# A decoder layer on eight cores: the expert FFN in plain fp32, the causal mask ahead of the scores, and new orders of work

### What is the reference?

```python
x = layernorm(x + own_attention(x))        # causal; q = x W_UQ, c = x W_DKV, k = c W_UK, v = c W_UV, then W_O
x = layernorm(x + cross_attention(x, ctx)) # 512 keys, no mask
probs = softmax(x @ Wg); top_w, top_i = top_k(probs, 2); top_w /= sum(top_w) + 1e-8
h = square(relu(einsum('td,edh->teh', x, W1)))
y = einsum('teh,ehd->ted', h, W2)
x = layernorm(x + einsum('te,ted->td', combine, y))   # combine: top_w at the chosen experts, else 0
```

### What was edited?

- FFN: sixteen items, one expert and one tile each; `hidden` is one fp32 matmul for each half of the hidden width in place of three fp32r products. The high and low parts of `W1` and of the tokens, and the GpSimd, ScalarE and VectorE instructions that made them, are gone. Four buffers of `relu` and `sq` in place of three, three banks for `expert_out` in place of two. Items 0 to 7 are squared by VectorE, 8 to 15 by ScalarE.
- Mask: `put_mask` writes the mask into the score banks, and the own scores are added to it; before, the mask was added after the scores.
- The orders on TensorE, ScalarE, VectorE and GpSimd are rewritten, and GpSimd's waits are laid out anew.

```diff
-    def __init__(self, e, tiles):
-        self.e, self.tiles = e, tiles
-        self.width = len(tiles) * P
-        self.rows = slice(tiles[0] * P, tiles[0] * P + self.width)
-
-
-EARLY = 5
-ITEMS = ([Item(e, (0,)) for e in range(EARLY)] + [Item(e, (0, 1)) for e in range(EARLY, E)]
-         + [Item(e, (1,)) for e in range(EARLY)])
-BOTH = EARLY
-for n, i in enumerate(ITEMS):
-    i.n = n
-    i.combined = sum(len(b.tiles) for b in ITEMS[:n + 1])
-for i in ITEMS:
-    i.by_act = i.n >= BOTH
-    i.squares = sum(b.by_act == i.by_act for b in ITEMS[:i.n + 1])
+    def __init__(self, n):
+        self.n, self.e, self.t = n, n % E, n // E
+        self.rows = slice(self.t * P, (self.t + 1) * P)
+        self.squared_by = SQUARED_BY[n]
+        self.squares = SQUARED_BY[:n + 1].count(self.squared_by)
+
+
+SQUARED_BY = "vvvvvvvvaaaaaaaa"
+ITEMS = [Item(n) for n in range(QT * E)]
+RELU_BUFS = 4
...
-        ps_expert = (ps_score[:, 3, :], ps_key[:, 0, :])
+        ps_expert = (ps_score[:, 3, :], ps_key[:, 0, :], ps_key[:, 1, :])
...
+            def square(n):
+                nonlocal whole
+                i = ITEMS[n]
+                pool.wait_ge(relu_done, n + 1)
+                if n >= RELU_BUFS:
+                    pool.wait_ge(y_full, n - RELU_BUFS + 1)
+                after_spreads()
+                h = relu[:, n % RELU_BUFS, :]
+                pool.tensor_tensor(sq[:, n % RELU_BUFS, :], h, h, ALU.mult).then_inc(squared[i.squared_by], 1)
+                whole = squared[i.squared_by], i.squares
...
             spread_cross(cross[3])
-            pool.wait_ge(q_spread_done, G * 2 * NG)
-            split_w1(0)
             layer_norm(1)
-            split_w1(1)
-            pool.wait_ge(w1_lo_done, 2)
...
+            def put_mask(u):
+
+                if u.n:
+                    pe.wait_ge(max_read, u.n)
+                else:
+                    pe.wait_ge(const_set, 3)
+                for g in range(G):
+                    mm(ps_score[:, g, u.keys - P:u.keys], ident16[:, :], mask16[:, :], start=True, stop=False,
+                       skip_group_check=True)
 
             def scores_by_query(u):
 
@@ -407,16 +419,12 @@
                     pe.wait_ge(kc_stacked, NG)
                 else:
                     pe.wait_ge(k_stacked, u.batches)
-                if u.n:
+                if u.cross:
                     pe.wait_ge(max_read, u.n)
-                else:
-                    pe.wait_ge(const_set, 3)
                 for g in range(G):
                     r = head_rows(g)
-                    last = mm(ps_score[:, g, 0:u.keys], q[r, u.j, u.q], k[r, u.j, 0:u.keys], start=True, stop=u.cross)
-                if not u.cross:
-                    for g in range(G):
-                        last = mm(ps_score[:, g, u.keys - P:u.keys], ident16[:, :], mask16[:, :], start=False, stop=True)
+                    last = mm(ps_score[:, g, 0:u.keys], q[r, u.j, u.q], k[r, u.j, 0:u.keys], start=u.cross, stop=True,
+                              skip_group_check=True)
                 last.then_inc(score_full, 1)
...
             def hidden(n):
 
                 i = ITEMS[n]
-                if n in (0, BOTH):
-                    pe.wait_ge(x2_hi_done, i.tiles[-1] + 1)
+                pe.wait_ge(x2_read, i.t + 1)
                 if n == 0:
-                    pe.wait_ge(w1_lo_done, len(W1_AFTER))
+                    pe.wait_ge(w1_in, 16 * len(W1_AFTER))
                     pe.wait_ge(max_read, len(UNITS))
                 if n >= len(ps_hidden):
                     pe.wait_ge(relu_done, n - len(ps_hidden) + 1)
                 for c in range(2):
                     w = slice(i.e * HID + c * P, i.e * HID + (c + 1) * P)
-                    out = ps_hidden[n % len(ps_hidden)][:, c * i.width:(c + 1) * i.width]
-                    mm(out, w1_hi[:, w], x2_hi[:, i.rows], start=True, stop=False)
-                    mm(out, w1_lo[:, w], x2_hi[:, i.rows], start=False, stop=False)
-                    if n in (0, BOTH) and c == 0:
-                        pe.wait_ge(x2_lo_done, i.tiles[-1] + 1)
-                    last = mm(out, w1_hi[:, w], x2_lo[:, i.rows], start=False, stop=True)
+                    last = mm(ps_hidden[n % len(ps_hidden)][:, c * P:(c + 1) * P], w1[:, w], x2T[:, i.rows],
+                              start=True, stop=True)
                 last.then_inc(h_full, 1)
 
             def expert_out(n):
                 i = ITEMS[n]
-                pe.wait_ge(sq_by_a if i.by_act else sq_by_v, i.squares)
+                pe.wait_ge(squared[i.squared_by], i.squares)
                 if n == 0:
                     pe.wait_ge(w2_in, 16 * len(W2_AFTER))
-                if n >= 2:
-                    pe.wait_ge(acc_done, ITEMS[n - 2].combined)
+                if n >= len(ps_expert):
+                    pe.wait_ge(acc_done, n - len(ps_expert) + 1)
                 else:
                     pe.wait_ge(exp_done, ALL_CHUNKS)
-                for k in range(len(i.tiles)):
-                    for c in range(2):
-                        tokens = slice(c * i.width + k * P, c * i.width + (k + 1) * P)
-                        last = mm(ps_expert[n % 2][:, k * D:(k + 1) * D], sq[:, n % 3, tokens], w2[:, i.e, c, :],
-                                  start=(c == 0), stop=(c == 1))
+                for c in range(2):
+                    last = mm(ps_expert[n % len(ps_expert)][:, 0:D], sq[:, n % RELU_BUFS, c * P:(c + 1) * P],
+                              w2[:, i.e, c, :], start=(c == 0), stop=(c == 1))
                 last.then_inc(y_full, 1)
...
             project_q(0)
+            project_k(0)
             project_q(1)
-            project_k(0)
+            put_mask(own[0])
             project_k(1)
+            scores_by_query(own[0])
             project_q(2)
-            scores_by_query(own[0])
+            put_mask(own[1])
             project_k(2)
-            own_values()
             scores_by_query(own[1])
             cross_keys(0)
+            put_mask(own[2])
+            scores_by_query(own[2])
+            own_values()
+            scores_by_key(own[0], 0)
+            put_mask(own[3])
+            scores_by_query(own[3])
             cross_values()
-            scores_by_key(own[0], 0)
-            scores_by_query(own[2])
+            scores_by_key(own[1], 0)
+            put_mask(own[4])
+            scores_by_query(own[4])
             cross_keys(1)
-            scores_by_query(own[3])
             cross_keys(2)
-            scores_by_key(own[1], 0)
-            scores_by_query(own[4])
+            scores_by_key(own[2], 0)
+            put_mask(own[5])
+            scores_by_query(own[5])
...
             turn_outputs(cross[7])
             hidden(1)
+            hidden(2)
             turn_ctx(3)
+            hidden(3)
+            hidden(4)
+            project_out(3)
             expert_out(0)
-            project_out(3)
-            hidden(2)
-            hidden(3)
             expert_out(1)
-            hidden(4)
-            turn_x(3)
+            hidden(5)
             expert_out(2)
-            expert_out(3)
-            gate_logits(1)
-            hidden(5)
             hidden(6)
             hidden(7)
+            turn_x(3)
+            expert_out(3)
+            expert_out(4)
             hidden(8)
+            gate_logits(1)
+            expert_out(5)
             hidden(9)
-            expert_out(4)
-            expert_out(5)
+            hidden(10)
             expert_out(6)
-            hidden(10)
             expert_out(7)
-            expert_out(8)
             hidden(11)
             hidden(12)
+            hidden(13)
+            expert_out(8)
             expert_out(9)
+            hidden(14)
+            hidden(15)
             expert_out(10)
             expert_out(11)
             expert_out(12)
+            expert_out(13)
+            expert_out(14)
+            expert_out(15)
...
-                    copy(x2_hi[:, cols], ps_x[:, 0:P]).then_inc(x2_hi_done, 1)
                     copy(x2T[:, cols], ps_x[:, 0:P]).then_inc(x2_read, 1)
...
             def square(n):
                 act.wait_ge(relu_done, n + 1)
-                if n >= 3:
-                    act.wait_ge(y_full, n - 2)
-                width = 2 * ITEMS[n].width
-                nc.scalar.activation(sq[:, n % 3, 0:width], relu[:, n % 3, 0:width], ACT.Square).then_inc(sq_by_a, 1)
+                if n >= RELU_BUFS:
+                    act.wait_ge(y_full, n - RELU_BUFS + 1)
+                nc.scalar.activation(sq[:, n % RELU_BUFS, :], relu[:, n % RELU_BUFS, :], ACT.Square)\
...
             stack_q(0)
             stack_k(0)
+            maxima(own[0])
+            stack_k(1)
             stack_q(1)
-            stack_k(1)
-            maxima(own[0])
             stack_q(2)
+            maxima(own[1])
             stack_k(2)
-            maxima(own[1])
-            stack_cross_k(0)
             maxima(own[2])
             maxima(own[3])
+            stack_cross_k(0)
+            maxima(own[4])
```

(175 more changed lines are left out.)

65 lines of the change are left out of this document (25 added, 40 removed).

### Where does the old version spend its time?

One profiled execution on the slowest core, in us unless ns is written; L12 is line 12 of the kernel. 1 busy time (PEld: TensorE's weight loads), 2 busy tenths in 40 slices (PEclk: granted clock), 3 DMA queues, 4 the chain that ended last, 5 costly groups with the idle time before them and its releaser, 6 DMA issues.

```text
span 88.2 us, 2081 instructions; the slowest of 8 cores (84.5 to 88.2 us)
## 1 busy us (share of the span) xinstructions
PE 79.2 (90%) x737; PEld 52.4 (59%) x737; DVE 58.8 (67%) x131; ACT 48.5 (55%) x113; POOL 39.3 (45%) x88
## 2 busy tenths in 40 slices
PE   4999999999798898579999999999999999999910
PEld 1325777344364564235555665467797999999800
DVE  5912887696977169948267997995028887455461
ACT  2313648376437862235186986989894246972500
POOL 7993878733334566689902768942000110000220
PEclk9999999999999999955589999999999999999995
DMA  1998000053440000124040400000000000000002
GB/s 8 235 198 280 10 1 1 1 135 112 120 104 17 0 7 4 56 69 119 5 119 7 111 9 0 1 1 8 0 7 0 0 0 0 0 0 7 0 0 59
DMA packets 3017, 4.00 MB, mean 45 GB/s; under 512 B 928, under 2 KB 1440, under 8 KB 3008
## 3 DMA queue, kind: packets, MB, share of 16 engines
q1 hardware_dynamic: 2816, 3.79, 16.7%
q10 hardware_dynamic: 192, 0.08, 0.3%
HBM read 3.71 MB, written 0.13 MB: 44 GB/s over the span
## 4 chain that ended last, share of the span: by engine, by line
PE 70%; DVE 9%; DMA 7%; issue 5%; ACT 4%; POOLq 1%; POOL 1%; SPq 0%
PE ps_key L433 16%; PE ps_u L455 11%; DMA q_spread<-max_rows 7%; PE ps_score L416 6%; PE ps_score L400 5%; DVE neg_max L1038 4%; PE ps_key L592 3%; PE ps_score L592 3%; PE ps_score L577 3%; PE ps_score L574 3%; ACT probs L793 2%; PE ps_key L541 2%; PE ps_score L573 2%; PE ps_u L476 2%; PE ps_key L555 2%
## 5 line engine op out<-in xcount | busy, mean ns | idle before, releaser
L1038 DVE TENSOR_REDUCE neg_max<-ps_score 128x4 fp32r<-128x2048 f32 (+2 forms) x16 | 26.0, 1625 | 6.8 <-PE ps_score L416 5.0
L793 ACT ACTIVATE probs<-ps_key 128x512 f32<-128x512 f32 x44 | 24.7, 596 | 9.0 <-PE ps_key L433 8.1
L433 PE MATMUL ps_key<-q_spread,k_cross 128*128 128x512 f32 x32 | 14.6, 515 | 0.9 <-DMA q_spread<-max_rows 0.9
L298 POOL TENSOR_TENSOR rstd<-var_eps,minus_half 128x1 f32<-128x1 f32 x6 | 3.4, 559 | 25.2 <-DVE var_eps L1060 25.2
L321 POOL TENSOR_SCALAR q_spread<-q_cross 32x128 fp32r<-32x128 f32 x32 | 9.3, 291 | 8.2 <-DVE q_cross L1014 5.0
L455 PE MATMUL ps_u<-probs,v_cross 128*32 128x128 f32 x256 | 10.3, 295 | 0.0
L336 POOL TENSOR_SCALAR_AFFINE_SELECT probs<-probs 128x512 f32<-128x512 f32 x8 | 5.8, 727 | 8.6 <-ACT probs L793 8.6
L433 PEld LDWEIGHTS ps_key<-q_spread,k_cross 128*128 128x128 f32 x32 | 6.2, 214 | 4.7 <-ACT probs L793 2.1
L455 PEld LDWEIGHTS ps_u<-probs,v_cross 128*32 128x32 f32 x256 | 6.8, 116 | 3.2 <-issue 2.1
L870 ACT ACTIVATE relu<-ps_score 128x256 f32<-128x256 f32 (+1 forms) x13 | 5.5, 432 | 4.6 <-PE ps_score L577 4.2
L310 POOL TENSOR_SCALAR q_spread<-q_own 32x256 fp32r<-32x256 f32 x16 | 6.4, 398 | 2.9 <-DVE q_own L1006 1.4
(11 more groups left out here) (130 smaller groups left out, 140.5 us busy)
## 6 DMA issues: line engine op xcount, KB each, us to landing
w<-w_dram SPq DMA_DIRECT2D x8, 256.0 KB, 3.3
cross_pack<-cross_pack_dram SPq DMA_DIRECT2D x1, 384.0 KB, 6.4
x_pack<-x_pack_dram SPq DMA_DIRECT2D x1, 256.0 KB, 4.2
ctxT_in<-ctx_dram SPq DMA_DIRECT2D x1, 256.0 KB, 5.3
w_k_cross<-w_k_cross_dram SPq DMA_DIRECT2D x1, 256.0 KB, 5.5
q_spread<-max_rows SPq DMA_DIRECT2D x16, 2.0 KB, 1.6
tok_pack<-tok_pack_dram SPq DMA_DIRECT2D x1, 196.0 KB, 6.4
x_pack<-x_pack_dram SPq DMA_DIRECT2D x1, 144.0 KB, 3.4
```

The costliest lines, as they stand in the source:

```text
L433: mm(ps_key[:, KEY_BANK[s], :], (k_cross if u.cross else k_own)[:, u.j, u.order[c] * P:(u.order[c] + 1) * P], q_spread[:, u.t, u.j, :], st ...
L793: nc.scalar.activation(probs[:, s % PROB_BUFS, :], ps_key[:, KEY_BANK[s], :], ACT.Exp, scale=SCALE)\
L1038: v.tensor_reduce(out=neg_max[:, u.n, 0:ROW:MAX_STEP], in_=ps_score[:, :, 0:u.keys], axis=AX.X, op=ALU.max, negate=True).then_inc(max_read, 1)
```

### How fast was the old version?

| what | us |
|---|---|
| time, median of 3 runs (lowest to highest) | 89.89 (89.63 to 91.88) |
| the profiled execution: its time / span of its slowest core | 90.17 / 88.2 |
| spans of the eight cores | 84.5 to 88.2 |
| mean granted TensorE clock of the eight cores | 0.947 (the 88.2 us core) to 0.995 |
| TensorE busy in the span (matmuls / weight loads) | 79.2 / 52.4 |
| VectorE / ScalarE / GpSimd busy | 58.8 / 48.5 / 39.3 |
| chain that ended last: share of TensorE / VectorE / DMA | 70% / 9% / 7% |

### Did it help?

Change in run time: -3.9%.

The changed kernel takes 86.5 us (median of 4 runs, 85.79 to 87.7) against 90.75 us for the kernel before in the same session: a ratio of 0.961, 95% interval 0.948 to 0.974. In a later session it was 0.957 (0.943 to 0.970). Faster by about 4%, 3.5 to 3.9 us. The forecast was 87.3 us. In some executions, among them the profiled one of the kernel before, the cores of one die show a lower clock and the time is longer; the ratios, and the spans and shares in the table of the experiments, leave such executions out.

A forecast was written before the change was run, and what follows sets the result against it. The prediction took TensorE to bound the kernel, by number and pace of instructions in the FFN. Its sum was 89.9 - 1.7 - 0.2 - 0.7 = 87.3 us, with a range of 85.3 to 89.5.

The forecast's parts named there:

- The first term: FFN hidden layer on TensorE: 64 fp32 instructions replace 78 fp32r ones, 8.8 us before and 7.1 after, 1.7 us less.
- the second: FFN tail: a third bank for the outputs takes small waits for the combining out, put at 0.2 us.
- the third: Own attention: VectorE takes own maxima ahead of cross keys; full gain 1.5 us, counted as 0.7 for a possibly late move.
- The orders of the cross attention: Cross attention: new orders counted as nothing, since TensorE has little idle time there.
- the stretch at clock 0.53: TensorE: 5 us at lower clock; longer gaps could lengthen it, another costing about 2.4 us, within a 91.4 us slower case.
- the mask could fill a wait: Own attention: the mask costs TensorE the same as before, but ahead of the scores it can fill a wait; no size.
- The splits on GpSimd: Splits on GpSimd and VectorE, gone with the new FFN: mostly off the path, with no gain counted.

### Why was the prediction right, and where its steps missed?

The forecast was 87.3 us, made of 1.7 us for fewer instructions in the FFN, 0.2 us for closed gaps there and 0.7 us from the new order of the own attention. The kernel took 86.5 us, a ratio of 0.961 (0.948 to 0.974). The direction and the size hold. The first term was right, the second was too small, the third was not there, and two gains that were put at nothing came in its place: 0.55 us in the cross attention, and about 0.9 us from cores that keep the full clock. That the total came within 0.8 us is in part luck.

**The main cause.** The FFN is 2.0 us shorter on every core at full clock: 17.63 to 17.71 us before on five cores, 15.73 to 15.75 after on ten. The kernel before with nothing but the new FFN had full-clock spans of 82.6 us against 84.7. The hidden layer needs 64 fp32 instructions in place of 78 fp32r ones, and both kinds follow each other at 0.11 to 0.12 us. That an fp32 product in one matmul costs less than three fp32r products is what was forecast, and the mechanism is shown. The Trainium skill, page "FP8 and Floating Point Precision", section "TensorE Precision Notes", says that a true fp32 matmul goes through the array in four passes. An estimate from that page's passes, with 128 columns at 2.4 GHz, is 0.213 us for a matmul; the trace has two instructions of 0.112, 0.224 us, and agrees.

**The gaps in the FFN** were put at 0.2 us and gave more. Of the 17.70 us before, 72 of the 78 instructions lie in the stretch (54 at 0.11 and 18 at 0.12, 8.1 us), of the 15.74 after 60 of the 64 (60 at 0.112, 6.7 us): 1.4 us of the 2.0 by instructions, 0.6 by closed gaps and waits. The other 0.2 us by instructions falls in item 0, ahead of the stretch. Which of the third bank, the fourth buffer and the order closed the gaps was not taken apart.

**The 0.7 us from the own attention** are not there. The step that failed took a place in the chain of waits for a saving at the end. Counted from the first own maximum, that of own unit 4 came 0.6 us earlier (7.85 for 8.45 us), as the new order of VectorE intended, but that of own unit 7 came no earlier (medians 15.97 and 15.35 us), and the first cross maximum started only 0.2 us earlier in the span (31.83 and 32.07), less than cores of one kernel differ. The likely reason is that the cross keys that were pushed back had to be made all the same before the cross attention; no run puts them back alone.

**The orders of the cross attention** were counted as nothing, as TensorE has little idle time there. On cores at full clock the stretch from the first cross maximum to the last turn of the outputs took 30.59 to 31.02 us after the change and 31.19 to 31.55 before, 0.55 us less by the medians. So the attention did end some 0.9 us earlier (medians 62.59 and 63.45), which is near the forecast 0.7, but for other reasons. Which part of the change shortens the cross attention was not taken apart.

**What was missing: the half clock.** The prediction took the stretch at clock 0.53 as a fixed cost and as a danger only. Sparing it was another part of the gain. The time is that of the slowest of eight cores, and that core is mostly one that lost the full clock for a while. In the kernel before 25 of 72 core spans had a mean clock of 0.985 or more, in the changed one 34 of 48 (77 of 224 and 52 of 88 with every execution counted). With nothing changed but nine idle matmuls in TensorE's waits, the kernel before had 23 of 24 and was 1.9% faster (ratio 0.981, 0.966 to 0.995), 1.7 us; its slowest core went from 87.9 to 86.2 us. That is what sparing nearly every core is worth in the kernel before; the change spares fewer. With both kernels on one chip its slowest core went from 87.9 to 84.1 us: full-clock spans 2.9 us shorter (85.3 and 82.4), which agrees with the 2.0 of the FFN and the 0.9 of the attention, and the slowest core 1.7 us above them in place of 2.6, which is 0.9 us from the clock. These spans are of four and three executions, so the 0.9 is a rough figure. A TensorE at 1.2 GHz in place of 2.4 was preceded by waits each time it was looked at: behind a late move of maxima (1.57 us idle, 2.24 busy us of 4), behind the wait for a norm (1.65 us idle), behind the gaps around 35 us. The Trainium skill, page "TensorE: Matmul & The Clock Gate", section "HAM oscillation — how this bites in real kernels", describes the same kind of thing, waits for a DMA between groups of matmuls that send TensorE back to the low clock. These traces agree in kind, with idle gaps of 1.57 and 1.65 us and a granted clock of 0.58 and 0.66 in the stretch behind; the waits in the page's kernel are longer.

**How the change spares the clock** is shown in part. The new order asks for the move of own unit 4 earlier and has other work for TensorE ahead of it: TensorE was busy 3.62 to 4.00 us of the four from 20 to 24 us on all 32 profiled cores with the new orders, 2.18 to 3.55 on 24 cores with the old, and the clock fell there on five of those and on none of the new. The mask ahead of the scores fills a wait at 12 us that the new orders open (the kernel before was busy all four us from 10 to 14). With the mask put back behind the scores, TensorE was busy 3.21 in place of 3.50 us of these four, the clock fell between 14 and 16 us on four of eight cores, and at full clock the own maxima from the first to the last took 16.5 in place of 15.97 us. The prediction said that the mask could fill a wait, and gave it no price. Most of the half clock sets in around 35 us, and there the new order is no fuller: TensorE was busy 3.96 and 3.75 us of the five from 33 to 38 in the mean of the cores of the two profiled executions after the change, 3.79, 3.89 and 3.95 in the three with the old orders. Yet the half clock came there on 6 of 16 profiled cores after the change, against 18 of 24 with the old orders. Two cores with the same gaps there, in the kernel before, did not even have the same clock. Why the half clock comes there less often is not settled.

**The splits on GpSimd** were called mostly off the path. That holds for the order before. With the new attention and the old FFN, TensorE waited 1.65 us behind a split for the norm of tile 1, the clock fell there on four of eight cores, and the kernel was no faster than before (1.017, 1.000 to 1.034). Only with the splits gone did the new orders gain, so the parts of the change don't add up one by one.

### What carries over to other kernels?

A kernel on all cores ends with its slowest core, so look at the granted clock of every core and at what TensorE did before it fell; a short wait there can cost more than its length, and filling it, with useful work or even with idle matmuls, can be worth as much as shortening a chain. Read the length of a stretch on every core at full clock, not on one pair: the first maxima of the cores of one execution start up to about 1 us apart. Three split products are worth replacing by one fp32 product when the instructions follow each other at the same pace: count instructions, not columns. An earlier place for one link of a chain is a gain only if the links pushed back aren't needed for the same end.

### What did the runs show of the hardware?

- An fp32r product of 256 columns took 0.118 us, one of 128 columns 0.11 us, and each of the two instructions of an fp32 matmul of 128 columns 0.112 us. Half the columns saved nearly nothing in fp32r.
- Cores of one execution of the same program differ in the clock altogether: in the kernel before two cores kept the full clock and had 84.5 us, where another lost it at 37 us and had 88.2.
- The same waits don't always bring the half clock: ahead of 36 us, cores 4 and 6 of the kernel before had the same idle gaps on TensorE (0.16, 0.20 and 0.46 us); core 4 fell to half, and core 6 kept the full clock.
